# Sixteen weight chunks kept on chip between two passes, and another order of loads at a stage boundary

**Profile.** The page is one execution under the profiler, slowest core; times in us unless marked ns, Lnnn a source line. Parts: engine busy times, 40 slices in busy tenths (PEclk is TensorE's granted clock), DMA queues, the critical chain, the costliest instruction groups (busy, mean ns, idle before and its releaser), DMA issues.

```text
span 1761.8 us, 23411 instructions; the slowest of 8 cores (1754.3 to 1761.8 us)
## 1 busy us (share of the span) xinstructions
PE 1709.5 (97%) x7748; PEld 865.0 (49%) x7748; DVE 1083.9 (62%) x1906; ACT 460.6 (26%) x604; POOL 181.3 (10%) x202
## 2 busy tenths in 40 slices
PE   6999999997999999999999999999999999999997
PEld 4776666653344444444444444444444444444443
DVE  2488777837656666655555656666666666666642
ACT  1377788764511111111111111111111111111110
POOL 1000399014400000000000000000000000000000
PEclk9999999998999999999999999999999999999999
DMA  9999799975612222222222222222222222222112
GB/s 296 295 295 282 249 296 292 287 226 158 181 49 54 61 54 55 55 54 54 54 55 61 64 64 63 55 54 55 54 55 63 58 55 58 57 54 55 43 36 60
DMA packets 209492, 196.56 MB, mean 112 GB/s; under 512 B 174944, under 2 KB 174944, under 8 KB 208352
## 3 DMA queue, kind: packets, MB, share of 16 engines
q1 hardware_dynamic: 204480, 165.72, 34.6%
q0 software_dynamic: 1872, 18.35, 3.3%
q10 hardware_dynamic: 3024, 11.01, 2.0%
HBM read 136.32 MB, written 16.78 MB: 87 GB/s over the span
## 4 chain that ended last, share of the span: by engine, by line
PE 78%; DVE 8%; issue 4%; POOL 3%; DMA 2%; ACT 2%; SPq 0%; DVEq 0%; ACTq 0%; POOLq 0%
PE ps_y L898 25%; PE ps_a L923 20%; PE ps_a L916 19%; POOL wst L382 3%; PE ps_m L760 3%; PE ps_a L864 2%; PE ps_a L866 2%; PE ps_y L847 2%; PE ps_y L841 2%; DVE h L577 2%; DMA xb<-x 1%; PE ps_a L813 1%; PE ps_a L823 1%; DVE xb L525 1%; DVE xb L563 1%
## 5 line engine op out<-in xcount | busy, mean ns | idle before, releaser
L923 PE MATMUL ps_a<-wu,xq 128*128 128x512 fp8e4 x2048 | 487.0, 381 | 11.7 <-DVE h L577 10.7
L916 PE MATMUL ps_a<-wg,xq 128*128 128x512 fp8e4 x2048 | 487.6, 381 | 7.7 <-ACT sg L736 7.7
L736 ACT ACTIVATE sg<-ps_a,sgu 128x512 f32<-128x512 f32 x256 | 175.8, 687 | 1079.2 <-PE ps_a L916 1071.3
L898 PE MATMUL ps_y<-wd,hqT 128*128 128x512 fp8e4 x2048 | 447.3, 379 | 3.5 <-DVE xb L563 3.5
L577 DVE TENSOR_TENSOR h<-sg,ps_a 128x512 f32<-128x512 f32 x256 | 175.2, 685 | 420.8 <-PE ps_a L923 401.0
L923 PEld LDWEIGHTS ps_a<-wu,xq 128*128 128x128 f16 x2048 | 199.9, 98 | 259.6 <-issue 27.5
L916 PEld LDWEIGHTS ps_a<-wg,xq 128*128 128x128 f16 x2048 | 198.2, 98 | 253.4 <-issue 21.6
L898 PEld LDWEIGHTS ps_y<-wd,hqT 128*128 128x128 f16 x2048 | 200.2, 98 | 245.6 <-issue 4.4
L452 DVE TENSOR_REDUCE mpar<-ps_m 128x1 f32<-128x512 f32 x256 | 170.5, 686 | 84.2 <-PE ps_m L760 82.4
L580 DVE TENSOR_REDUCE hmx<-h 128x1 f32<-128x512 f32 x256 | 175.7, 686 | 27.5 <-DVE h L577 1.4
L376 POOL TENSOR_TENSOR rst<-vep,mhalf 128x1 f32<-128x1 f32 x64 | 35.1, 548 | 1354.2 <-DVE vep L510 1354.2
(11 more groups left out here) (82 smaller groups left out, 956.7 us busy)
## 6 DMA issues: line engine op xcount, KB each, us to landing
wst<-wgT SPq DMA_DIRECT2D x64, 512.0 KB, 6.2
wst<-wuT SPq DMA_DIRECT2D x64, 512.0 KB, 6.3
wst<-wdT SPq DMA_DIRECT2D x43, 512.0 KB, 6.6
xb<-x SPq DMA_DIRECT2D x32, 512.0 KB, 3.9
out<-xb SPq DMA_DIRECT2D x32, 512.0 KB, 2.6
xts<-xT POOLq DMA_DIRECT2D x7, 2048.0 KB, 16.4
wst<-wdT ACTq DMA_DIRECT2D x21, 512.0 KB, 4.5
xts<-xT POOLq DMA_DIRECT2D x4, 512.0 KB, 12.8
```

The source lines that it names most:

```text
L736: s.activation(sg[:, k % 2, :], ps_a[:, k % 2, :], ACTF.Silu, bias=0.0, scale=sgu[:, t % 4, 0:1]).then_inc(sm["sil"], 1)
L898: i = pe.matmul(ps_y[:, hf_, :], hqT[:, t % 2, oc, :], wd8[:, oc, hf_ * 512:(hf_ + 1) * 512], start=(oc == 0), stop=(oc == NOC - 1))
L916: i = pe.matmul(ps_a[:, k % 2, :], xq[:, t % 2, ic, :], wg8[:, ic, ob * 512:(ob + 1) * 512], start=(ic == 0), stop=(ic == NHC - 1))
L923: i = pe.matmul(ps_a[:, 2 + k % 2, :], xq[:, t % 2, ic, :], wu8[:, ic, ob * 512:(ob + 1) * 512], start=(ic == 0), stop=(ic == NHC - 1))
```

**Starting point.**

| | before |
|---|---|
| median of 3 runs | 1762.02 us (1760.53 to 1850.57) |
| profiled execution, its time | 1763.37 us |
| its span (slowest core; the eight lie at 1754.3 to 1761.8) | 1761.8 us |
| TensorE busy | 1709.5 us (97%) |
| VectorE / ScalarE / GpSimd busy | 62% / 26% / 10% |
| DMA queues, the largest | 165.72 MB, 34.6% of 16 engines |
| TensorE in the chain that ended last | 78% |

**Task.**

```python
q, k, v = x @ w_q, x @ w_k, x @ w_v                # 1024 -> 128, one head
h = softmax(q @ k.T / sqrt(128)) @ v * mask
x = layernorm(x + h @ w_o)
def weight_quant(w):                               # one scale for a whole matrix
    s = 1 / clip(mean(abs(w)), 1e-5)
    return clip(round(w * s), -1, 1) / s
def act_quant(x):                                  # one scale for each row
    s = 127 / clip(max(abs(x), -1), 1e-5)
    return clip(round(x * s), -128, 127) / s
def bitlinear(x, w):
    return act_quant(x) @ weight_quant(w).T
g = silu(bitlinear(x, w_gate)) * bitlinear(x, w_up)   # 1024 -> 4096
x = layernorm(x + bitlinear(g, w_down))               # 4096 -> 1024
```

**Modification.**

- The order of pass 1 over gate and up is changed, so that its last 16 chunks (48 to 63) are the first 16 of pass 2 (64 to 79). They are loaded into 16 buffers of their own, in the space that the fp8 gate and up weights take later, and stay there; pass 2 reads them there instead of loading them again. ScalarE writes its absolute values of those to a scrap buffer.
- More chunks in attention's steps: 23 a block in blocks 4 to 6 (21 before), and two in each of the first five steps of block 7. Inside attention 169 chunks are worked on, and 23 are left for the first tiles.
- Four more staging buffers in those tiles, in the space of the attention values and of the transposed activations. The loads of these chunks are all issued by SyncE; ScalarE does its chunk work one block later, behind the Silu.
- x of tile 1 is loaded ahead of the weights that are then outstanding. It takes the attention buffer that is free first.
- The output projection and the statistics of tile 0 stand two steps later in block 7.

```diff
@@ -32,18 +32,22 @@
 NST = 13
 NSTL = 5
 NSTM = 176
+NSTX = 4
 NXT = 4
 NX = 6
 LAG = 2
 
-N_LAST = 162
+N_LAST = 169
 
 
 CH = []
 for _w in (0, 1):
     for _r in range(NHC):
-        for _c in range(4):
+        for _c in (1, 2, 3):
             CH.append((1, _w, _r, _c))
+for _w in (0, 1):
+    for _r in range(NHC):
+        CH.append((1, _w, _r, 0))
 for _c in range(4):
     for _w in (0, 1):
         for _r in range(NHC):
...
@@ -60,7 +64,7 @@
 _cv = _ca = _cq = _cw = 0
 for _i, (_p, _w, _r, _c) in enumerate(CH):
     if _p == 1:
-        ABS_COL[_i] = _cv + _ca
+        ABS_COL[_i] = 32 * _w + (_r if _w == 2 else 4 * _r + _c)
         ON_ACT[_i] = _i % 2 == 1
         if ON_ACT[_i]:
             _ca += 1
...
@@ -83,26 +87,15 @@
 ND1 = 160
 
 
-SLOT, USE, PREV = [], [], []
-_cnt, _last = [0] * NST, [None] * NST
-for _i in range(NCH):
-    _s = _i % NST if _i < ND1 else _i % NSTL
-    if ND1 <= _i < NSTM:
-        _s = (0, 9, 1, 10, 2, 11, 3, 12, 4)[_i % 9]
-    SLOT.append(_s)
-    PREV.append(_last[_s])
-    _cnt[_s] += 1
-    USE.append(_cnt[_s])
-    _last[_s] = _i
-
-
-
+
+ATT_TWO = [(1, 4, 7, 10, 13)] * 3 + [(4, 7, 10, 13)]
+ATT_TWO += [(1, 3, 5, 7, 9, 11, 13)] * 3 + [range(6)]
 ATT_CH = {}
 SUM_AT, SC_AT = [], []
 _n, _wait = 0, 0
 for _b in range(NQB):
     for _j in range(16):
-        k = 2 if _j in (1, 4, 7, 10, 13) else 1
+        k = 2 if _j in ATT_TWO[_b] else 1
         for _e in (NGU1, ND1):
             if _n < _e:
                 k = min(k, _e - _n)
...
@@ -120,20 +113,45 @@
 N_ATT = _n
 assert N_ATT == N_LAST
 
+
 N_FB = 20
-FFN_CH = {}
+FFN_CH, FFN_AT = {}, {}
 _left = NCH - _n
 for _z in range(N_FB):
     k = _left * (_z + 1) // N_FB - _left * _z // N_FB
-    FFN_CH[(_z // NOB, _z % NOB)] = list(range(_n, _n + k))
+    FFN_CH[_z] = list(range(_n, _n + k))
+    for _i in FFN_CH[_z]:
+        FFN_AT[_i] = _z
     _n += k
 assert _n == NCH
 
 
-NEXT = {}
+
+KEPT = range(NGU1 - 16, NGU1)
+MOVED = range(NGU1, NGU1 + 16)
+
+SLOT, USE, PREV = [], [], []
+_cnt, _last = [0] * (NST + NSTX), [None] * (NST + NSTX)
 for _i in range(NCH):
-    if PREV[_i] is not None and PREV[_i] >= N_ATT:
-        NEXT[PREV[_i]] = _i
+    if _i in KEPT:
+        SLOT.append(None)
+        PREV.append(None)
+        USE.append(0)
+        continue
+    _s = (_i if _i < NGU1 else _i - 16) % NST if _i < ND1 else _i % NSTL
+    if ND1 <= _i < NSTM:
+        _s = (0, 9, 1, 10, 2, 11, 3, 12, 4)[_i % 9]
+    if _i >= NSTM:
+
+        _s = min([_z for _z in (*range(NSTL), *range(NST, NST + NSTX)) if _z < NST
+                  or _last[_z] is None or (_z >= NST + 2 and FFN_AT[_i] <= 2 * NOB)],
+                 key=lambda _z: -2 if _last[_z] is None else FFN_AT.get(_last[_z], -1))
+    SLOT.append(_s)
+    PREV.append(_last[_s])
+    if _i not in MOVED:
+        _cnt[_s] += 1
+    USE.append(_cnt[_s])
+    _last[_s] = _i
 
 
 MX_AT = [2, 2, 3, 2, 2, 3, 2, 2, 3, 2, 2, 3, 2, 2, 0, 0]
...
@@ -185,8 +204,10 @@
     vtok = at("vtok", 128, [P, NT, DH], F32R)
     pt = at("pt", 144, [P, 3, 2, 512], F32R)
     mrow = at("mrow", 156, [P, 2, 512], F32R)
-    wst = [at("wst%d" % i, 160 + 4 * i if i < NSTL else 64 + 4 * (i - NSTL),
-              [P, 1024], F32) for i in range(NST)]
+    wst = [at("wst%d" % i, 160 + 4 * i if i < NSTL else 64 + 4 * (i - NSTL) if i < NST
+              else 128 + 4 * (i - NST), [P, 1024], F32) for i in range(NST + NSTX)]
+    keep = [at("keep%d" % i, 4 * i, [P, 1024], F32) for i in range(16)]
+    junk = at("junk", 188, [P, 2, 1024], F32)
     wof = at("wof", 184, [P, D], F32)
     wqkv = at("wqkv", 188, [P, NHC, 3 * DH], F32R)
     vt = at("vt", 200, [P, 512], F32R)
...
@@ -194,8 +215,8 @@
 
     h = at("h", 112, [P, FF], F32)
     hqT = at("hqT", 128, [P, 2, NOC, P], F16)
-    xb = [at("xb0", 184, [P, D], F32), at("xb1", 144, [P, D], F32),
-          at("xb2", 148, [P, D], F32), at("xb3", 152, [P, D], F32),
+    xb = [at("xb0", 184, [P, D], F32), at("xb1", 152, [P, D], F32),
+          at("xb2", 144, [P, D], F32), at("xb3", 148, [P, D], F32),
           at("xb4", 160, [P, D], F32), at("xb5", 164, [P, D], F32)]
     sg = at("sg", 156, [P, 2, 512], F32)
     xq = at("xq", 180, [P, 2, NHC, P], F16)
...
@@ -260,7 +281,8 @@
             if t == 0:
                 sy.wait_ge(sm["wob"], 1)
             elif t < 4:
-                sy.wait_ge(sm["av"], 128)
+
+                sy.wait_ge(sm["av"], 125 + t)
             elif t < NX:
                 sy.wait_ge(sm["wq"], QUANT[96][0])
                 sy.wait_ge(sm["wqv"], QUANT[96][1])
...
@@ -271,11 +293,20 @@
 
         def w_load(i):
             _, w, r, c = CH[i]
+            src = wsrc[w][r * P:(r + 1) * P, c * 1024:(c + 1) * 1024]
+            if i in MOVED:
+                return
+            if i in KEPT:
+                sy.wait_ge(sm["pv"], NQB)
+                sy.dma_start(out=keep[i - KEPT[0]][:], in_=src
+                             ).then_inc(sm["kl%d" % (i - KEPT[0])], 16)
+                return
             if PREV[i] is not None:
                 sem, n = FREE[PREV[i]]
                 sy.wait_ge(sm[sem], n)
-            sy.dma_start(out=wst[SLOT[i]][:],
-                         in_=wsrc[w][r * P:(r + 1) * P, c * 1024:(c + 1) * 1024]
+            if SLOT[i] >= NST:
+                sy.wait_ge(sm["av"], 128)
+            sy.dma_start(out=wst[SLOT[i]][:], in_=src
                          ).then_inc(sm["wl%d" % SLOT[i]], 16)
 
         def turn_x(t):
...
@@ -290,6 +321,9 @@
             sy.wait_ge(sm["hf"], t + 1)
             if t >= 2:
                 sy.wait_ge(sm["yd"], t - 1)
+            else:
+
+                sy.wait_ge(sm["wq"], FREE[_last[NST + 2 * t + 1]][1])
             sy.dma_start_transpose(out=hqT[:, t % 2, :, :], in_=hf[:]
                                    ).then_inc(sm["th%d" % (t % 2)], 16)
 
...
@@ -323,13 +357,18 @@
                     x_load(0)
                 if b == NQB - 1 and j == 13:
                     turn_x(0)
-        while n_ld < N_ATT or PREV[n_ld] < N_ATT:
+        x_load(1)
+        while n_ld < NCH and (PREV[n_ld] is None or PREV[n_ld] < N_ATT):
             w_load(n_ld)
             n_ld += 1
-        for t in (1, 2, 3):
-            x_load(t)
+        x_load(2)
+        x_load(3)
         for t in range(NT):
             for ob in range(NOB):
+                z = t * NOB + ob
+                while n_ld < NCH and FFN_AT.get(PREV[n_ld], -2) + 2 <= z:
+                    w_load(n_ld)
+                    n_ld += 1
                 if (t, ob) == (0, 2):
                     turn_sums(NQB - 1)
                 if ob == 2 and t >= 1:
...
@@ -378,8 +417,14 @@
         def w_shift(i):
 
             _, w, r, c = CH[i]
-            gp.wait_ge(sm["wl%d" % SLOT[i]], 16 * USE[i])
-            gp.tensor_scalar(wst[SLOT[i]][:], wst[SLOT[i]][:], wscal[:, w:w + 1], MAGIC,
+            src = wst[SLOT[i]]
+            if i in MOVED:
+                src = keep[i - MOVED[0]]
+                sem, n = FREE[PREV[i]]
+                gp.wait_ge(sm[sem], n)
+            else:
+                gp.wait_ge(sm["wl%d" % SLOT[i]], 16 * USE[i])
+            gp.tensor_scalar(wst[SLOT[i]][:], src[:], wscal[:, w:w + 1], MAGIC,
                              ALU.mult, ALU.add).then_inc(sm["wy"], 1)
             n_y[0] += 1
             if not ON_ACT[i]:
...
@@ -401,13 +446,13 @@
                         gp.wait_ge(sm["wsc"], 2)
                     if CH[i][0] == 2:
                         w_shift(i)
-                if b == NQB - 1 and j == 7:
+                if b == NQB - 1 and j == 9:
                     rstd((1, 0))
         for t in range(3):
             for ob in range(NOB):
                 if ob == 1:
                     rstd((1, t + 1))
-                for i in FFN_CH.get((t, ob), []):
+                for i in FFN_CH.get(t * NOB + ob, []):
                     w_shift(i)
         for t in range(3, NT):
             if t >= LAG + 1:
...
@@ -476,8 +521,12 @@
                                 saturate=False).then_inc(sm["wqv"], 1)
                 return
             k = ABS_COL[i]
-            v.wait_ge(sm["wl%d" % SLOT[i]], 16 * USE[i])
-            v.tensor_reduce(wpar[:, k:k + 1], wst[SLOT[i]][:], AX.X, ALU.add,
+            src = wst[SLOT[i]] if i not in KEPT else keep[i - KEPT[0]]
+            if i in KEPT:
+                v.wait_ge(sm["kl%d" % (i - KEPT[0])], 16)
+            else:
+                v.wait_ge(sm["wl%d" % SLOT[i]], 16 * USE[i])
+            v.tensor_reduce(wpar[:, k:k + 1], src[:], AX.X, ALU.add,
                             apply_absolute_value=True).then_inc(sm["wav"], 1)
 
         def w_sum(lo, hi):
...
@@ -655,8 +704,6 @@
                     post_out(t - LAG - 1)
                 if ob == (1 if t < 3 else 4) and t + 1 < NT:
                     pre_quant(t + 1)
-                for i in FFN_CH.get((t, ob), []):
-                    chunk(i)
             h_quant(t)
         for t in range(NT - LAG - 1, NT):
             post_stats(t)
...
@@ -668,6 +715,15 @@
             p, w, r, c = CH[i]
```

(23 more changed lines are left out.)

**After the run.** New time over old: 0.993, so faster.

The changed kernel takes 1749.04 us (median of 5 runs; before 1762.02). The ratio is 0.993, with a 95% interval of 0.9912 to 0.9947: some 13 us, or 0.7%, faster. The profiled execution took 1748.11 us, and its cores' spans lie at 1742.7 to 1746.6 us.

A forecast was written before the change was run, and what follows sets the result against it. The prediction took TensorE, busy for 97% of the span, to bound the kernel. From 1762 us it took 20 us gained in the first tiles and added 2 us lost in attention, giving 1744 us, range 1736 to 1758.

The forecast's parts named there:

- Some 23.5 us can be recovered in the first tiles: Where attention hands over to feed-forward: 16.8 us of idle TensorE in four windows plus about 6.7 us of clock loss.
- About 85% of it, 20 us, goes: At the hand-over to the first feed-forward tiles: about 85% of the gaps and clock loss was expected to go, 20 us.
- The x of tile 1 sits 16.7 us behind staged weights: At the hand-over: x queues 16.7 us; its consumer on VectorE holds the gate product, which holds TensorE.
- A late weight chunk, reloaded into one of few buffers, holds ScalarE: Second cause read from the chain at the hand-over: a late chunk in few staging buffers; no size of its own.
- Fewer chunks and more loaded early release ScalarE: First tiles: 23 chunks instead of 30, more loaded early, Silu ahead of the chunk; part of the 20 us.
- Attention loses 2 us: Blocks 4 to 6 take 23 chunks instead of 21: GpSimd 45.6 us of 44, DMA 323 GB/s; 2 us lost.
- the first cause, the late x: At the hand-over: x of tile 1 waiting 16.7 us in the queue behind staged weights, first of two causes.
- the main term: The expected gain at the hand-over to the first feed-forward tiles, 20 us.

**Why the prediction was right in direction and range, and too hopeful by 5 us.**

The main cause of the gain is the order in which DMAs reach the queues where attention hands over to the first feed-forward tiles: x of tile 1 goes ahead of the outstanding weights, and the refills of the staging buffers come from SyncE, in one program order with the transposing DMA of tile 1's quantised x and most of them behind it, and no longer from ScalarE's queue beside it. With these two parts alone the old kernel took 1750.28 us, ratio 0.992 (0.9902 to 0.9938), against 1749.04 us and 0.993 for the whole change. The early x alone gave 0.9996, and the changed kernel with x behind the weights again 1.0031. The second matters less where the rest of the change is in place: with the refills alone put back on ScalarE's queue the changed kernel took 1752.36 us (0.9935); it then issued four of them around that DMA on core 0, where the old kernel with the early x alone issued nine.

- *Some 23.5 us can be recovered in the first tiles.* Right: the stretch from the first gate to the first down product was 107.7 us where 83.9 would do without gaps.
- *About 85% of it, 20 us, goes.* This is the step that failed most: 14.1 us went, 59%. The prediction took the gaps it saw as the only ones. In tiles 1 and 2 of the kernel before, ScalarE's Silu came late and left gaps of 3.2 and 2.6 us; in the changed kernel ScalarE ends no gap, but VectorE's statistics and quantisation of the next tile, one block apart, now do, with 1.3, 3.4 and 2.7 us in tiles 0, 1 and 2, the same within 0.1 us on each core. It was not the late x that had hidden them: with x behind the weights again, all else as changed, the gaps of 3.4 and 2.7 us stayed. With the quantisation two blocks later the stretch fell from 93.6 to 85.5 us, and TensorE's idle time in it from 7.5 to 1.2.
- *The x of tile 1 sits 16.7 us behind staged weights.* Right as a reading of the chain, and needed: with x behind the weights again the gap returned (10.5 to 15.2 us on the eight cores). But not enough: the early x alone only moved the wait to the next DMA of the same tile, which took 16.7 to 24.9 us instead of 4.9 to 6.1.
- *A late weight chunk, reloaded into one of few buffers, holds ScalarE.* Misread for the gaps of 3.2 and 2.6 us in tiles 1 and 2. ScalarE waited for GpSimd, and GpSimd not for a load: it idled 18.1 and 10.7 us until VectorE's statistics of the next tile were there, and then took two and five chunks in a row without a wait. For tile 1 of the slowest core (GpSimd, then ScalarE's Silu, then TensorE):

```profile
434.41 0.55 POOL L376 TENSOR_TENSOR rst<-vep,mhalf 128x1 f32<-128x1 f32 x1 [18.14 <-DVE vep L510]
434.95 2.64 POOL L382 TENSOR_SCALAR wst<-wst,wscal 128x1024 f32<-128x1024 f32 x2
...
439.59 0.69 ACT L736 ACTIVATE sg<-ps_a,sgu 128x512 f32<-128x512 f32 x1 [0.57 <-ACT wd L681]
...
440.42 2.72 PE L916 MATMUL ps_a<-wg,xq 128*128 128x512 fp8e4 x8 [3.16 <-ACT sg L736]
```

  The reload of 4.2 us that the chain shows from 437.4 us ended after TensorE had gone on.
- *Fewer chunks and more loaded early release ScalarE.* ScalarE was released, but no time came of it that the two parts above do not give. With 30 chunks left, not 23, the changed kernel took 1749.81 us (0.993), and the two parts alone needed neither kept chunks nor more buffers: ScalarE then still ended 6.6 us of TensorE's idle time and VectorE 1.8, against 0 and 7.5 in the changed kernel. The prediction named the move of ScalarE's work, but not that its queue stopped loading, which is the part that counts.
- *Attention loses 2 us.* Mis-sized, and small: the first gate product came 0.6 us later by the mean of the cores. The working asked GpSimd for 45.6 us of work in 44; it stayed at 41.8, since it worked with no pause over 0.16 us before as after (the 64 chunks of gate and up from 202.9 to 307.8 us, and from 202.3 to 308.3), and attention hardly waited for it (from 100 to 380 us TensorE was idle for 2.4 and 3.2 us). DMA moved 293 and 326 GB/s where 323 was asked for.

The sum was 20 - 2 = 18 us; the trace has 14.1 - 0.6 = 13.5, and with the end 13.9 by the mean spans. So the direction and the first cause, the late x, were right; that the time fell within the range is owed to the range's width as well, as the main term was 6 us too large.

The Trainium skill's page "DMA: Bandwidth & Descriptors" says, in the section "Issuing engines are not separate DMA queues", that DMAs started by ScalarE, SyncE or GpSimd run on the same 16 DMA engines and interleave. The times here fit it: the transposing DMA on SyncE's queue took 14.3 to 24.9 us in the two kernels that had the early x and refills on ScalarE's queue, and 6.2 to 12.4 us in the four that had the early x and sent the refills on SyncE's own queue. Its section "Queues, rings and completion order" says that each DMA engine takes turns between queues that have work, a packet at a time; no run here shows single turns, only times that fit it.

What stays open: moving the refills to SyncE also delays them and spares ScalarE the issuing; how much is due to the shared DMA engines and how much to the later loads was not separated. Nor was the later quantisation tried in the old kernel with the two parts alone, where ScalarE and not VectorE ends most of the idle time.

**What to carry to other kernels.**

When a load is pulled ahead, follow its data through every DMA that it still has to take: here the early x only met a slower transposing DMA, until the loads beside it were put in one program order with it. Before counting a gap's whole length as gain, ask what the engine that ends it would do next if the wait were gone; here VectorE's two jobs in a row held TensorE for 7.5 of the 9.7 us that were not won. A saved load is worth nothing where no engine waits for loads: the kernel with the two parts and no kept chunk was as fast.

**What the runs showed of the hardware that was not expected.**

The same transposing DMA of a 128 x 1024 fp16 tile took 3.9 us where the loads ahead of it had landed (x behind the weights, all eight cores), 6.2 to 12.4 us behind loads in its own queue, and up to 24.9 us with a second queue loading beside it. Waits for DMA differ from core to core (6.3 to 10.2 us for the late x in the kernel before), whereas the gaps of VectorE's own chain were equal on all of them (3.40 to 3.42 us in tile 1 of the changed kernel, and 3.15 to 3.18 in tile 1 of the kernel before): in these runs the spread over the cores told the two kinds apart.
